# Both sine halves ahead of the residual sums and of GpSimd's cosine product in a local attention with xPos

### What is the reference?

```python
def rotate_half(x):
    x1, x2 = jnp.split(x, 2, axis=-1)
    return jnp.concatenate([-x2, x1], axis=-1)

q = q * cos * scale + rotate_half(q) * sin * scale
k = k * cos / scale + rotate_half(k) * sin / scale
...
sim = jnp.einsum('bhwid,bhwjd->bhwij', bq, bk)     # 8 heads, windows of 64, this window and the one before
attn = jax.nn.softmax(jnp.where(mask, -big, sim), axis=-1)
out = jnp.einsum('bhwij,bhwjd->bhwid', attn, bv)
...
x = x + o @ wo
```

### What was edited?

The second sine half moves ahead of the residual sums on DVE. The cosine product on POOL waits for both sine halves of its tile rather than for the first, and does so from tile 3 of each layer on; the cosine product of tile 2, which waited for the first half before, now waits for no sine half.

```diff
--- before.py
+++ after.py
@@ -422,8 +422,8 @@
 
                 def front(t, T, u):
                     pool.wait_ge(s_scaled, 3 * (TILES // CHUNK * l + t // CHUNK + 1))
-                    if t >= 2:
-                        pool.wait_ge(s_ts, 2 * T + 1)
+                    if t >= 3:
+                        pool.wait_ge(s_ts, 2 * T + 2)
                     pool.wait_ge(s_qs, T + 1)
                     pool.wait_ge(s_ks, T + 1)
                     after(pool, s_tt, 2 * (T - 1))
@@ -1222,9 +1222,10 @@
                         times_sin(t + 2, T + 2, u, 0)
                     if t >= 2:
                         save_out(t - 2, T - 2, u)
-                        residual(t - 2, T - 2)
                     if t + 2 < TILES:
                         times_sin(t + 2, T + 2, u, 1)
+                    if t >= 2:
+                        residual(t - 2, T - 2)
                     if t < TILES:
                         invert_sums(t, T, u)
                 each_tile(0, TILES + 2, step)
```

### Where does the old version spend its time?

One profiled execution on the slowest core, in us unless ns is written; L12 is line 12 of the kernel. 1 busy time (PEld: TensorE's weight loads), 2 busy tenths in 40 slices (PEclk: granted clock), 3 DMA queues, 4 the chain that ended last, 5 costly groups with the idle time before them and its releaser, 6 DMA issues.

```text
span 526.9 us, 12230 instructions
## 1 busy us (share of the span) xinstructions
PE 453.6 (86%) x4284; PEld 365.1 (69%) x4284; DVE 348.3 (66%) x1105; ACT 356.0 (68%) x1007; POOL 267.3 (51%) x249
## 2 busy tenths in 40 slices
PE   6687889988997699999984998996899999994973
PEld 3456778886776588888863776775688888863752
DVE  2666445548899777777643555998677777635474
ACT  2334434342996888878878475996888788877664
POOL 6652430001343666666651565980866666542791
PEclk9989999997998999999998798997999999997996
DMA  8442400000232322223382000333122222210002
GB/s 256 138 99 43 82 1 0 1 2 0 109 130 86 128 82 83 82 83 89 87 184 46 0 1 33 128 120 111 42 83 81 83 81 83 83 41 0 0 2 80
DMA packets 42185, 37.71 MB, mean 72 GB/s; under 512 B 21986, under 2 KB 28428, under 8 KB 42124
## 3 DMA queue, kind: packets, MB, share of 16 engines
q1 hardware_dynamic: 42124, 36.92, 23.8%
HBM read 27.47 MB, written 9.44 MB: 70 GB/s over the span
## 4 chain that ended last, share of the span: by engine, by line
PE 40%; DVE 31%; ACT 9%; issue 5%; POOL 5%; DVEq 0%; POOLq 0%; ACTq 0%
DVE big L1197 8%; PE ps L682 6%; PE ps L714 6%; PE ps L552 4%; DVE ss L1152 3%; DVE qk_all L1140 3%; DVE ss L1146 3%; PE ps L693 3%; PE ps L770 3%; PE ps L772 3%; PE ps L771 3%; DVE nmax L1037 3%; DVE ot L1209 3%; PE ps L572 2%; ACT big L903 2%
## 5 line engine op out<-in xcount | busy, mean ns | idle before, releaser
L903 ACT ACTIVATE big<-big,smax 128x128 f32<-128x128 f32 x256 | 99.3, 391 | 21.0 <-DVE smax L1197 21.0
L430 POOL TENSOR_TENSOR big<-qk_all,scaled 128x1024 f32<-128x1024 f32 x32 | 77.0, 2406 | 53.9 <-DVE big L1174 23.6
L453 POOL TENSOR_TENSOR big<-big,sinv 128x1024 f32<-128x1024 f32 x32 | 60.7, 1897 | 38.0 <-DVE sinv L1203 38.0
L659 PE MATMUL ps<-ident,big 128*128 128x128 f32 x256 | 64.9, 293 | 8.2 <-DVE big L1174 2.5
L1197 DVE CUSTOM_DVE_ANT_0 big<-ps,mask,qinv 128x128 f32<-128x128 f32 x240 | 67.7, 347 | 4.2 <-PE ps L682 1.1
L659 PEld LDWEIGHTS ps<-ident,big 128*128 128x128 f32 x256 | 37.2, 145 | 16.8 <-issue 10.5
L903 ACT ACTIVATION_READ_ACCUMULATOR big<-big,smax 128x1 f32 x256 | 48.3, 189 | 0.0
L417 POOL CAST hs_hi<-x 128x128 fp32r<-128x128 f32 x16 | 4.6, 290 | 75.2 <-DVE x L1080 54.9
L572 PE MATMUL ps<-qk_all,big 128*128 128x128 f32 x272 | 37.6, 283 | 5.2 <-DVE big L231 2.7
L693 PE MATMUL ps<-ident,big 128*128 128x128 f32 x256 | 38.9, 274 | 3.5 <-POOL big L453 1.8
L845 ACT ACTIVATE big<-ps,bias 128x129 f32<-128x129 f32 (+15 forms) x16 | 18.7, 1168 | 34.4 <-DVE bias L1040 34.4
(11 more groups left out here) (162 smaller groups left out, 1251.1 us busy)
## 6 DMA issues: line engine op xcount, KB each, us to landing
v_dram<-v_tmp SPq DMA_DIRECT2D x32, 256.0 KB, 2.0
vs<-v_dram SPq DMA_DIRECT2D x32, 256.0 KB, 2.8
vm<-v_dram SPq DMA_DIRECT2D x62, 128.0 KB, 3.1
scaled<-in_xpos SPq DMA_DIRECT2D x8, 512.0 KB, 6.5
qk_all<-in_rope SPq DMA_DIRECT2D x4, 512.0 KB, 8.9
wqkv<-in_w_qkv SPq DMA_DIRECT2D x2, 768.0 KB, 4.2
big<-in_x SPq DMA_DIRECT2D x4, 256.0 KB, 8.2
out<-qk_all SPq DMA_DIRECT2D x4, 256.0 KB, 2.3
```

The source lines that it names most:

```text
L430: g.tensor_tensor(tc[u].rearrange("p (s h) d -> p s h d", s=2), qk_all[:, t].rearrange("p (s h) d -> p s h d", s=2), scaled[:, 0, :, t:t + ...
L453: g.tensor_tensor(pr.rearrange("p (b k) -> p b k", b=8), sc[u].rearrange("p (b k) -> p b k", b=8), sinv[:, :, None].to_broadcast([P, 8, P] ...
L659: mm(ps[:, bank, P * g:P * (g + 1)], cos[:, c:c + P], ident[:], is_transpose=True, start=True, stop=False)
L903: act_fn(sc[u][:, P * c:P * (c + 1)], sc[u][:, P * c:P * (c + 1)], ACT.Exp, scale=-1.0, bias=smax[:, u, c:c + 1], accum_out=ssum[:, c:c + ...
```

### What were the times without the change?

| | |
|---|---|
| time, median of 3 (lowest, highest) | 529.58 us (528.02, 530.99) |
| profiled execution: its own time, its span | 528.71 us, 526.9 us |
| busy share of the span: PE, DVE, ACT, POOL | 86%, 66%, 68%, 51% |
| mean granted clock of TensorE | 0.952 |
| first and last cosine product of the span | 156.4 us, 449.7 us |
| starts of two cosine products that follow each other, mid-layer | 205.06 us, 211.42 us: 6.36 us a tile |

### What happened to the run time?

The edit cost 0.51% of the run time.

| | before | after |
|---|---|---|
| time, median of 20 (lowest, highest) | 529.56 us (528.02, 531.24) | 531.06 us (529.75, 536.88) |
| ratio, 95% interval | | 1.0051 (1.0028 to 1.0075) |
| profiled execution: its own time, its span | 528.71 us, 526.9 us | 533.27 us, 531.5 us |
| mean granted clock of the profiled execution | 0.952 | 0.954 |

The medians differ by 1.50 us (0.28%); the ratio is larger because 4 of the 20 executions of the changed kernel took 536.4 to 536.9 us, at a mean granted clock of 0.944 to 0.947 where the other 16 had 0.954 to 0.957. Without these four the means of the two kernels differ by 1.54 us (0.29%).

What follows compares the result with a forecast made beforehand. A chain through DVE and PE was taken to set the 6.36 us round. Round losses less the head's gain gave 1.0 to 1.6 us a layer; with 1.2, 2.4 us for both: 532.0 us, range 529.9 to 534.2.

Steps and rivals of the forecast that it cites:

- the rounds: From tile 3 on in each layer: late keys cost 0.10 to 0.15 us a tile, 1.2 to 1.8 us a layer over 12 tiles.
- the heads: Start of each layer: tile 2's cosine product no longer waits; tile 3's gives most back, about 0.4 us a layer stays gained.
- the second sine half is not on the chain: The 6.36 us round runs through maxima, first sine half, output copy, projection L714, last transposes, scores; moving the second shortens nothing.
- the product ends about 0.5 us too late for the keys: Cosine product on POOL ends near 259.72, not 0.83 + 2.36 us after the first half's start; keys start about 0.5 us late.
- the last tile: Last tile of each layer: no sine half to hide behind, so it pays some 0.2 us more.
- the two readings of the slack: PE's spare time before L714: 0.17 us by the row, 0.3 us if the four transposes before it take 0.44 us of issue.

### Why was the prediction right on the rounds, wrong on the heads and too high in its sum?

The prediction was 532.0 us, a loss of 2.4 us; measured were 531.06 us and a loss of 1.50 us between the medians. The steady rounds went as forecast, in mechanism and in size; the head of each layer did not, and what the rest of the kernel did was not foreseen.

**The cause.** GpSimd's cosine product now waits for two sine halves with the copy of the output between them, so it starts 1.2 us later (4.20 us after the maxima of its round, 3.00 before) and ends after TensorE is through with the scores. TensorE then stands idle before the keys, 0.25 and 0.45 us in turn, and two rounds take 12.92 us in place of 12.72. Tile 3 to tile 15 takes 77.69 and 77.67 us against 76.23, 2.90 us in both layers. With the keys' half of the product made first and awaited alone, the rounds are 6.36 us again and the kernel takes 526.7 us; with the values put ahead of the keys on TensorE, 6.36 us and 527.8 us. Both take the wait away and leave VectorE's new order and GpSimd's new wait, and in both the loss goes. For the rounds that cause is shown.

**Term by term.**

- Forecast: the second sine half is not on the chain, and moving it shortens nothing. Right. VectorE was waiting for the projection in the place where it went, as the kernel before shows in the idle time ahead of its residual:

```profile
213.20 0.61 DVE L1215 TENSOR_TENSOR xb<-ps,x 64x128 f32<-64x128 f32 x2 [1.31 <-PE ps L714]
```

  The next maxima start when the scores are done, with the changed kernel too.
- Forecast: the product ends about 0.5 us too late for the keys, TensorE has 0.2 to 0.3 us of slack, the rest is paid once in two rounds, 0.10 to 0.15 us a tile, and the last tile pays some 0.2 us more: 1.4 to 2.0 us a layer. Right, at the low end: 1.46 and 1.44 us a layer, of which 0.46 and 0.30 us in the last round (6.55 and 6.39 us where it had been 6.09) and about 0.1 us in each of the others. Of the two readings of the slack, 0.17 and 0.3 us, the larger was the true one: where TensorE does not wait for the copy, its projection starts 0.44 us after the four transposes ahead of it, and in the kernel before it started after 0.76 us. A lag on a path that reaches two tiles ahead counts half.
- Forecast: the head of each layer gains 0.4 us, since tile 2's product no longer waits. This step failed. TensorE's wait of 1.57 us for that product went. But the product, which had started 3.0 us after the layer's first maxima, now starts 3.8 and 2.8 us before them and holds VectorE up. In the first layer a sine half takes 2.61 us in place of 0.68, and in the second a small scaling of 128x128 elements takes 2.38 us in place of 0.21. With tile 2's wait dropped and nothing else changed the kernel took 530.52 us against 529.78, ratio 1.0008 (0.9988 to 1.0027): no gain. In the profiled executions the stretch from the first cosine product of a layer to the maxima of tile 3 went from 32.95 to 33.97 us in the first layer and from 33.77 to 33.73 in the second: a loss of about 1 us, where a gain of 0.8 us was forecast for both.
- What lies outside the local attention was taken as unchanged. It was not: 2.9 us were lost between tile 3 and tile 15 of the two layers, and 1.5 us in all. In the profiled executions, counted from the first projection of the local layers, the changed kernel is 1.8 us longer: 2.9 us in these rounds and 1.0 us in the first head, less 2.1 us elsewhere. With tile 2's wait left as it had been, so that only the rounds differed, the loss was 2.7 us between tile 3 and tile 15 and 1.5 us in all (531.24 us). The largest piece of what came back is in the first layer's feed-forward part: the stretch from the first gating product to the start of the last three took 18.93 us in the changed kernel and 20.06 before. This is TensorE's clock: its records in the first 5 us of that stretch, before and then after (stretch, length, busy us and instructions of PE, PEld, DVE, ACT and POOL, PEclk, DMA share, GB/s), are

```profile
core 0: us, PE busy (x) PEld busy (x) DVE busy (x) ACT busy (x) POOL busy (x), PEclk, DMA share, GB/s
293.39:298.39 5.00, 5.00 (x18) 3.67 (x17) 2.25 (x3) 2.60 (x5) 1.76 (x2) 0.75 0.00 0
```

```profile
298.58:303.58 5.00, 5.00 (x23) 3.83 (x22) 2.25 (x3) 3.78 (x7) 2.95 (x3) 1.00 0.00 0
```

The granted clock was 0.75 before (part of the stretch at the 1.2 GHz level, 18 matmuls) and 1.00 after (all of it at 2.4 GHz, 23 matmuls). In both kernels TensorE had been at 0.50 for the 5 us ahead of it. With tile 2's wait left as it had been the granted clock was 0.93 there, and the stretch took 19.25 us. Over all executions the median granted clock was 0.957 with only the rounds changed (12 executions) and 0.952 before (23), so the difference is not of one profile alone. But the same stretch took 20.17 us in the kernel with the values first, which came out faster. That a shift of the local stage brings a better moment for the rise of the clock is a reading of the traces; no run set out to test it, and why 1.5 us and not 2.9 are lost stays open.

The failed head (0.8 us of gain that did not come, and about 1 us of loss in the profile) and the time that came back outside have opposite signs, so the sum missed by less than its parts. That the total fell within the range owes something to luck.

**The head in the trace.** VectorE, then GpSimd, then TensorE at tile 3's keys in the changed kernel, first layer:

```profile
171.80 2.61 DVE L1174 TENSOR_TENSOR ts<-qk_all,scaled 128x512 f32<-128x512 f32 x1
```

```profile
171.52 2.35 POOL L430 TENSOR_TENSOR big<-qk_all,scaled 128x1024 f32<-128x1024 f32 x1 [5.66 <-PE ps L660]
```

```profile
186.85 0.30 PE L659 MATMUL ps<-ident,big 128*128 128x128 f32 x1 [0.75 <-POOL big L430]
```

The sine half starts 0.28 us into the product and ends 0.54 us after it. The keys of tile 1 wait for that half (0.82 us), and tile 3's product, which must wait for its own sine halves, still keeps TensorE waiting for 0.75 us. After the wait of 0.82 us TensorE worked through the keys and queries of tile 1 at a granted clock of 0.58, for most of that time at the 1.2 GHz level:

```profile
175.00:179.00 4.00, 3.30 (x16) 2.90 (x16) 3.72 (x20) 2.61 (x10) 0.00 (x0) 0.58 1.02 349
```

**What the two parts of the change are for each other.** The wait alone, with VectorE's order as before, took 609.4 us; the order alone 538.4 us; both 531.06 us. The order alone lets the second sine half start inside the cosine product, where it takes 2.53 us in place of 0.69, and rounds are 6.70 us. The wait alone closes a loop from the product over keys, projection and residual to the next sine half: 8.2 to 8.5 us a round where TensorE's granted clock stayed at 1.00, and 10.0 us in the 19 of 24 rounds where it did not (0.83 over a round). Together each removes most of the other's cost, and 0.10 us a round remains.

**Open.** Four of 20 executions of the changed kernel took 536.4 to 536.9 us. None of 12 did with tile 2's wait left as before, and none of 12 with that wait dropped and nothing else changed; why the whole change has them was not found. At a rate of 4 in 20, 12 executions would show none about one time in 15, so neither kernel alone clears its part of the change. The kernels with the keys' half first and with the values first came out 3.0 and 1.9 us below the kernel before, though their rounds are at most 0.2 us shorter in a layer; that rest was not traced.

### What carries over to other kernels?

When a producer is made to wait for more, work out where its end falls in the order of its consumer's engine, and divide what is late, less the consumer's slack, by the number of rounds that the path spans (here 0.5 us, 0.3 us and two rounds). Before letting a GpSimd product start early, look at what VectorE does meanwhile: a wait that looks superfluous may be what keeps two operations apart. And where a consumer waits for a product with two users, give the first user its half first, or let its engine do other work ahead of it: both won back more than the change had lost.

### What did the runs show of the hardware?

A product of two SBUF operands on VectorE and a product on GpSimd did not run at the same time. The sine half of 128x512 takes 0.69 us alone, and 2.53, 2.61 and 2.34 us where it started inside a GpSimd operation of 2.37, 2.35 and 1.90 us; in these three it ended 0.55, 0.54 and 0.55 us after that operation, so it did its work behind it and not beside it. The other way round, a cosine product that started inside a sine half took 2.68 us in place of 2.36; it ended 2.21 us after the sine halves, so some 0.15 us of it lay beside them. A scaling of 128x128 elements with one SBUF source was held up too (2.38 us for 0.21). The copy out of PSUM (0.68 us), the maxima (0.35 us) and a reciprocal (0.20 us) ran beside GpSimd at their usual length.

The Trainium skill, page "SBUF — State Buffer", section "SBUF: two separate sides", calls the pair of ports that VectorE and GpSimd share an exclusive lock, which a VectorE operation needs if it runs in a 2-port mode or, against a GpSimd operation that reads SBUF, if it has two SBUF inputs; whoever comes first keeps it for the whole instruction. The traces agree: the three ends at 0.54 to 0.55 us after GpSimd's are what a lock gives, and a shared bandwidth would not.

TensorE's clock moved rounds by more than the change did. With the wait changed and VectorE's order left as it was, TensorE stood idle ahead of the keys for about 2.35 us in nearly every round; a round took 8.45 us where the granted clock was 1.00 and 10.0 us where it was 0.83.
